# A two-layer decoder with routed experts: two token streams run half a group apart instead of side by side

**Profile.** How to read it: one execution, slowest core, us unless ns; L and a number is a source line. 1 busy time by engine, 2 the same in 40 slices (tenths; PEclk the granted TensorE clock), 3 DMA queues, 4 the chain that set the end, 5 groups by cost and what they waited for, 6 DMA issues and landing times.

```text
span 1087.5 us, 16710 instructions
## 1 busy us (share of the span) xinstructions
PE 809.4 (74%) x5848; PEld 535.5 (49%) x5892; DVE 622.6 (57%) x1896; ACT 373.3 (34%) x722; POOL 169.0 (16%) x196
## 2 busy tenths in 40 slices
PE   4877787877477476785786985679687678697897
PEld 3554554545166244253554554456435455444575
DVE  5565555655022355646566586656577657568566
ACT  2524333252024052521253632244442126353232
POOL 0027063260736201001001001000101000100100
PEclk9999999999789698966898995699897589899699
DMA  9401010000374500530000260000081000032000
GB/s 332 170 23 30 0 39 1 20 1 0 107 230 115 203 31 2 207 102 0 1 2 1 97 212 11 1 0 2 1 268 50 2 1 1 1 138 94 10 1 11
DMA packets 43167, 68.50 MB, mean 63 GB/s; under 512 B 24348, under 2 KB 33306, under 8 KB 41947
## 3 DMA queue, kind: packets, MB, share of 16 engines
q1 hardware_dynamic: 35355, 65.79, 18.5%
q0 software_dynamic: 5632, 0.77, 0.5%
q10 hardware_dynamic: 2112, 1.05, 0.3%
HBM read 39.56 MB, written 39.26 MB: 72 GB/s over the span
## 4 chain that ended last, share of the span: by engine, by line
PE 53%; DVE 26%; issue 8%; ACT 5%; POOL 4%; DMA 3%; DVEq 0%; SPq 0%; POOLq 0%; ACTq 0%
PE PS L550 10%; PE PS L544 9%; PE PS L527 7%; DVE mx L930 4%; DVE work L931 4%; PE PS L425 3%; DVE acc L1063 3%; PE PS L410 3%; DVE work L928 3%; PE PS L419 2%; PE PS L390 2%; POOL rstd L1241 2%; PE PS L319 2%; PE PS L370 2%; ACT work L669 2%
## 5 line engine op out<-in xcount | busy, mean ns | idle before, releaser
L1063 DVE SCALAR_TENSOR_TENSOR acc<-PS,gate,acc 128x128 f32<-128x128 f32 x512 | 143.9, 343 | 130.1 <-PE PS L550 130.0
L550 PEld LDWEIGHTS PS<-late,land 128*128 128x128 f32 x1024 | 144.4, 207 | 105.1 <-issue 104.2
L527 PE MATMUL PS<-warm_b,ones_b 128*128 128x512 bf16 x476 | 152.0, 419 | 27.7 <-DMA yrows<-made_rows 17.5
L550 PE MATMUL PS<-late,land 128*128 128x128 f32 x1024 | 147.8, 291 | 30.2 <-DVE acc L1063 30.2
L544 PE MATMUL PS<-xT,late 128*128 128x512 f32 x256 | 153.3, 685 | 18.8 <-ACT land L730 13.6
L1241 POOL TENSOR_TENSOR rstd<-ve,half 128x2 f32<-128x2 f32 x64 | 43.8, 701 | 794.7 <-DVE ve L832 794.7
L730 ACT ACTIVATE land<-PS 128x512 f32<-128x512 f32 x128 | 77.0, 602 | 127.9 <-PE PS L544 127.8
L1248 POOL DMA_INDIRECT taken_rows<-tab,dest x96 | 93.8, 978 | 91.8 <-DVE dest L1003 64.1
L669 ACT ACTIVATE work<-work 128x1024 f32<-128x1024 f32 x48 | 51.0, 1064 | 143.3 <-DVE work L931 143.3
L419 PE MATMUL PS<-cst,work 128*128 128x128 f32 x384 | 55.8, 292 | 38.7 <-ACT work L669 38.7
L625 ACT ACTIVATE xT<-PS 128x256 f32<-128x256 f32 x48 | 18.5, 385 | 192.0 <-PE PS L319 192.0
(11 more groups left out here) (176 smaller groups left out, 1086.6 us busy)
## 6 DMA issues: line engine op xcount, KB each, us to landing
relbuf<-big SPq DMA_DIRECT2D x16, 1016.0 KB, 4.6
work<-in_w SPq DMA_DIRECT2D x24, 352.0 KB, 5.0
big<-relbuf SPq DMA_DIRECT2D x32, 256.0 KB, 4.1
made_rows<-yrows SPq DMA_DIRECT2D x4, 1536.0 KB, 16.1
yrows<-made_rows SPq DMA_DIRECT2D x8, 768.0 KB, 7.1
ctx<-in_ctxT SPq DMA_DIRECT2D x16, 256.0 KB
late<-taken_rows SPq DMA_DIRECT2D x8, 402.0 KB, 6.9
taken_rows<-yrows SPq DMA_DIRECT2D x2, 1536.0 KB, 7.6
```

The lines of the kernel that those rows point to most:

```text
L527: mm(bank(bk), ones_b[:], warm_b[:], start=True, stop=True)
L550: last = mm(PS[:, output[(e - 1) % n], t * D:(t + 1) * D], he[:, (e - 1) % 2, t * P:(t + 1) * P], values[:, e - 1, :], start=True, stop=True)
L1063: last = V.scalar_tensor_tensor(acc[:, t, :], PS[:, output[(e - 1) % n], t * D:(t + 1) * D], gate[:, t, e - 1:e], acc[:, t, :], ALU.mult, ...
```

**Old kernel.**

| what | value |
|---|---|
| time, median of 2 runs | 1084.99 us (1082.85 to 1087.13) |
| profiled execution, its own time | 1089.28 us |
| span of the profiled execution | 1087.5 us |
| PE busy | 809.4 us (74%) |
| PE weight loads busy | 535.5 us (49%) |
| VectorE (DVE) busy | 622.6 us (57%) |
| ScalarE (ACT) busy | 373.3 us (34%) |
| GpSimd (POOL) busy | 169.0 us (16%) |
| mean granted TensorE clock, share of full | 0.874 |

**Computes.**

```python
x = _layernorm(x + _L0_attn_ref(x, ...))            # one head of 128
x = _layernorm(x + _L0_xattn_ref(x, ctx, ctx, ...)) # 16 heads of 8
x = _layernorm(x + _L0_ffn_ref(x, ...))             # routed: 6 of 64 experts, shared expert z
x = _layernorm(x + _L1_attn_ref(x, ...))
x = _layernorm(x + _L1_xattn_ref(x, ctx, ctx, ...))
x = _layernorm(x + _L1_ffn_ref(x, ...))

# inside _L1_ffn_ref
    x = _layernorm(src, ln1_g, ln1_b)
    ac = jnp.einsum('bihd,bjhd->bhij', q, k)
    bd = bd_full[:, :, jnp.arange(Ss)[:, None], rel]      # positions, shifted row by row
    att = jax.nn.softmax((ac + bd) * scale, axis=-1)
    src = src + jnp.einsum('bhij,bjhd->bihd', att, v).reshape(Bs, Ss, Ds) @ wo
    x2 = _layernorm(src, ln2_g, ln2_b)
    sel = jax.nn.sigmoid(x2 @ sel_w)
    scores, idx = jax.lax.top_k(sel, K)                   # K = 4 of 32
    gate = (jax.nn.one_hot(idx, E) * scores[..., None]).sum(-2)
    h = jax.nn.relu(jnp.einsum('bsd,edh->bseh', x2, keys))
    return src + jnp.einsum('bseh,ehd,bse->bsd', h, values, gate)
```

**Modification.**

`alternate` becomes `weave`: the piece that stream 1 issues in a turn is the one that stream 0 issued 9 turns before (stage A, groups of 18 turns) or 15 turns before (stage C, groups of 30 turns). So stage A takes 4 x 18 + 9 turns and stage C 4 x 30 + 15. The loops over groups are unrolled on every engine. Semaphores that both streams counted are now one per stream, as are the loads of the context, the loads of the routed rows and the stores of the output; the stores and loads that shift the position scores are issued per stream. GpSimd spreads the scatter over the turns of each stream, two rows' worth at a time. The experts of stage C work on one stream's two tiles at a time: matmuls with the keys have 256 columns instead of 512 and there are twice as many, each with its own weight load; the number of matmuls with the values and of accumulations stays. They are spread over 23 of the next group's 30 turns; those of the last group take two experts a turn. `hidden_bank` and `output_bank` give both streams the same two PSUM banks, until the last group. In the first turns of stages A and C the dummy matmuls of `pe_fill` are spread in the same way.

```diff
-def alternate(make, beside=None):
+def weave(chains, lag, sides=None):
+
+    turn, over, late = 0, [False] * STREAMS, [False] * STREAMS
+    while not all(over) or not all(late):
+        turns, stepped, ended = [s for s in range(STREAMS) if turn >= lag * s and not over[s]], False, []
+        here = [s for s in range(STREAMS) if turn >= lag * s]
         while turns:
-            m = turns.pop(0)
-            got = next(m, "over")
+            s = turns.pop(0)
+            got = next(chains[s], "over")
             if got == "step":
-                turns.append(m)
-                stepped = STREAMS
+                turns.append(s)
+                stepped = True
                 continue
-            if got == "over":
-                going.remove(m)
+            over[s] = got == "over"
             if not stepped:
-                along(1)
-        along(stepped)
+                ended.append(s)
+                late[s] = sides is None or next(sides[s], "over") == "over"
+        for s in here:
+            if s not in ended:
+                late[s] = sides is None or next(sides[s], "over") == "over"
+        turn += 1
...
-        MOE_BANKS = (6,), (7,)
-        LAST_BANKS = (6, 0), (7, 1)
+        def hidden_bank(g, s, e):
+
+            return 6 if g < GROUPS - 1 else (0, (3, 6)[e % 2])[s]
+
+        def output_bank(g, s, e):
+
+            return 7 if g < GROUPS - 1 else ((1, 2)[e % 2], (4, 5, 7)[e % 3])[s]
+
+        def spread(e):
+
+            return (e + 1) * MOE_TURNS // (E1 + 1) - e * MOE_TURNS // (E1 + 1)
+
+        def close(e):
+
+            return 1 if e % 2 else 0
...
+        def along(make, s, fill=None):
+
+            for turn in range(T_SECOND):
+                if fill is not None and turn + LAG_SECOND * s < T_SECOND:
+                    fill()
+                yield
+            for g in range(GROUPS):
+                last = g == GROUPS - 1
+                m = make(g, s, close if last else spread)
+                for turn in range(T_SECOND if not last else E1 // 2 + 8):
+                    next(m)
+                    yield
...
-            once(pe, L("q_ready"), u, s)
+            alone(pe, L("q_ready", s), u)
...
-            with pe.Fori(0, GROUPS) as g:
-                alternate(lambda s: pe_first(pe, g, s), pe_warm(WARM_TURNS))
+            weave([groups(lambda g, s: pe_first(pe, g, s), s) for s in range(STREAMS)], LAG_FIRST,
+                  [filled(GROUPS * T_FIRST, lambda: pe_fill(2)) for s in range(STREAMS)])
...
-        def pe_moe(pe, g, hidden, output):
+        def pe_moe(pe, g, s, plan):
...
-                    mm(bank(hidden[e % n]), keys[:, e, :], xT2[:], start=True, stop=True).then_inc(F1("he_mm"), 1)
+                    bk = hidden_bank(g, s, e)
...
+                    free(pe, bk)
+                    mm(bank(bk)[:, 0:SW], keys[:, e, :], xT2[:, tk], start=True, stop=True).then_inc(F1("he_mm", s), 1)
+                    busy[bk] = (F1("he_ready", s), n + e + 1)
                 if e:
...
+                    bk = output_bank(g, s, e - 1)
+                    pe.wait_ge(F1("he_ready", s), n + e)
+                    free(pe, bk)
+                    for t in range(ST):
+                        last = mm(bank(bk)[:, t * D:(t + 1) * D], he[:, (e - 1) % 2, SW * s + t * P:SW * s + (t + 1) * P],
                                   values[:, e - 1, :], start=True, stop=True)
-                    last.then_inc(F1("ye_mm"), 1)
+                    last.then_inc(F1("ye_mm", s), 1)
+                    busy[bk] = (F1("acc_done", s), n + e)
+                for _ in range(plan(e)):
+                    yield
...
-            pe.wait_ge(sem("y_in1"), 16)
+            pe.wait_ge(sem("y_in0"), 16)
             pe_fill(24)
-            alternate(lambda s: pe_second(pe, 0, s), pe_warm(LATE_WARM_TURNS))
-            pe.wait_ge(sem("kv_in"), 32)
-            with pe.Fori(0, GROUPS - 1) as g:
-                alternate(lambda s: pe_second(pe, g + 1, s), pe_moe(pe, g, *MOE_BANKS))
-            run_all(pe_moe(pe, GROUPS - 1, *LAST_BANKS))
+            weave([groups(lambda g, s: pe_second(pe, g, s), s) for s in range(STREAMS)], LAG_SECOND,
+                  [along(lambda g, s, plan: pe_moe(pe, g, s, plan), s, lambda: pe_fill(2)) for s in range(STREAMS)])
...
+T_FIRST, LAG_FIRST = 18, 9
+T_SECOND, LAG_SECOND = 30, 15
+MOE_TURNS = 23
```

More of the change, by code:

```diff
@@ L289, in tile, with alone, nth @@
             eng.wait_ge(name, u * (GT * per) + per * (STREAMS * t + s + 1))
+        def alone(eng, name, u, per=1):
+            eng.wait_ge(name, u * per + per)
+        def nth(eng, name, u, t, per=1):
+            eng.wait_ge(name, u * (ST * per) + per * (t + 1))
         def need_apart(eng, name, value):
@@ L304, in use_xT, with groups, filled @@
             return g * 4 + (2 * GROUPS + i)
-        MOE_BANKS = (6,), (7,)
-        LAST_BANKS = (6, 0), (7, 1)
+        def hidden_bank(g, s, e):
[6 more added lines that the diff above has]
+            return 1 if e % 2 else 0
+        def groups(make, s):
+            for g in range(GROUPS):
+                yield from make(g, s)
+                yield
+        def filled(turns, fill):
+            for _ in range(turns):
+                fill()
[3 more added lines that the diff above has]
+                if fill is not None and turn + LAG_SECOND * s < T_SECOND:
+                    fill()
+                yield
+            for g in range(GROUPS):
+                last = g == GROUPS - 1
+                m = make(g, s, close if last else spread)
+                for turn in range(T_SECOND if not last else E1 // 2 + 8):
+                    next(m)
+                    yield
         block = ctx.enter_context(nc.Block())
@@ L371, in pe_cross @@
                           wm[L.key + "v"], start=True, stop=True)
-            last.then_inc(L("v_mm"), 1)
+            last.then_inc(L("v_mm", s), 1)
             yield
             yield
-            once(pe, L("q_ready"), u, s)
+            alone(pe, L("q_ready", s), u)
             if rel is not None:
-                once(pe, L("v_ready"), u, s, per=2)
+                alone(pe, L("v_ready", s), u, per=2)
                 for t in range(ST):
@@ L384, in pe_cross @@
                         if m == 2:
-                            once(pe, L("ka_ready"), u, s)
+                            alone(pe, L("ka_ready", s), u)
                         if m == 0 or m >= 2:
@@ L401, in weighed_from @@
                 if t:
[L402 removed]
+                    nth(pe, L("o_ready", s), u, t - 1)
                 else:
[L404 removed]
+                    alone(pe, L("v_ready", s), u, per=2)
             def scores(t):
@@ L527, in pe_fill, with free @@
                 mm(bank(bk), ones_b[:], warm_b[:], start=True, stop=True)
[L529 to L533, removed]
-        def pe_moe(pe, g, hidden, output):
-            n = len(hidden)
-            pe.wait_ge(F1("sexp"), g * 2 + 2)
+        busy = {}
+        def free(pe, bk):
+            if bk in busy:
+                pe.wait_ge(*busy[bk])
+        def pe_moe(pe, g, s, plan):
+            _, tk = mine(s)
+            n = g * E1
@@ L647, in act_cross @@
             yield
-            once(a, L("k_mm"), u, s)
+            alone(a, L("k_mm", s), u)
             for hh in range(HH):
@@ L747, in _ @@
             a.wait_ge(sem("setup"), 1)
-            with a.Fori(0, GROUPS) as g:
-                alternate(lambda s: act_first(a, g, s))
+            weave([groups(lambda g, s: act_first(a, g, s), s) for s in range(STREAMS)], LAG_FIRST)
             def hidden(c):
@@ L770, in _ @@
                         scale=wgt[:, 4 * c + n:4 * c + n + 1]).then_inc(sem("yb_ready"), 1)
-            alternate(lambda s: act_second(a, 0, s))
-            with a.Fori(0, GROUPS - 1) as g:
-                alternate(lambda s: act_second(a, g + 1, s), act_moe(a, g, MOE_BANKS[0]))
-            run_all(act_moe(a, GROUPS - 1, LAST_BANKS[0]))
-            a.wait_ge(sem("out_done"), 16 * GROUPS + 16)
+            weave([groups(lambda g, s: act_second(a, g, s), s) for s in range(STREAMS)], LAG_SECOND,
+                  [along(lambda g, s, plan: act_moe(a, g, s, plan), s) for s in range(STREAMS)])
+            for s in range(STREAMS):
+                a.wait_ge(sem(f"out_done{s}"), 16 * GROUPS)
         V = nc.vector
@@ L941, in dve_cross @@
             yield
-            once(d, L("proj_mm"), u, s)
+            alone(d, L("proj_mm", s), u)
             yield from finish(tiles(bb))
@@ L1098, in _ @@
             d.wait_ge(sem("setup"), 1)
-            with d.Fori(0, GROUPS) as g:
-                ch = Chain(d, "v_chain_a", Norms(0, g, LN_FIRST))
-                alternate(lambda s: dve_first(d, ch, g, s))
+            norms = Norms()
+            chains = [Chain(d, f"v_chain{s}", norms) for s in range(STREAMS)]
+            finals = [Chain(d, f"v_final{s}", norms) for s in range(STREAMS)]
+            weave([groups(lambda g, s: dve_first(d, chains[s], g, s), s) for s in range(STREAMS)], LAG_FIRST)
```

(93 more changed lines are left out.)

300 lines of the change are left out of this document (125 added, 175 removed).

**Outcome.** Change in run time: +18.6%.

The changed kernel takes 1289.48 us (median of 2 runs, 1288.25 to 1290.71) against 1084.99 us: a ratio of 1.186, 95% interval 1.177 to 1.195. It is slower by about 204 us.

What follows compares the result with a forecast made beforehand. It took the order of work, not a full engine, to bound the kernel: both streams do the same piece together. Its terms, -60 - 34 + 27 + 15 - 9, made about -60 us: 1025 us, range 985 to 1078.

Steps and rivals of the forecast that it cites:

- The thin stretches at the end of each group go, 60 us gained: Stage C group ends, around 670, 850 and 1010 us: the lag puts one stream in its middle, gaining some 20 us each.
- 15 more turns, +27 us: Stage C: 15 more turns at about 5.2 us, less some 1.7 us in each of 30 one-stream turns, +27 us.
- the last experts -34 us: End of kernel: stream 0's last experts run beside stream 1's last 15 turns, stream 1's are half the work, -34 us.
- Twice the weight loads and hand-overs, +15 us: Stage C experts: 256 more key weight loads, mostly behind matmuls, and twice the hand-overs through two shared PSUM banks, +15 us.
- Stage A -9 us: Stage A: nine more turns cost about 11 us; overlap and a shorter scatter give some 20 back, -9 us.
- The way to the other side: Turns last as the slower piece, shared-bank hand-overs stop PE: 5.5 us a turn or worse, about 1110 us; slower: 0.10.

**Why the prediction was wrong.**

It said 1025 us, 985 to 1078, and gave 0.10 to what happened. The time is 1289.5 us.

**The main cause.** Three things, of about equal size, made the kernel slower, each measured by a run that took away one more of them. With both lags set to 0 the kernel took 1218.8 us in place of 1289.5, so running the streams apart costs 71 us. With the experts joint again on top (512 columns, one hand-over for four tiles) it took 1151.1 us, so handling them per stream costs 68 us. From there to the kernel before, 1085 to 1087 us, lie another 64 to 66 us of the rest of the rewrite. Where they are taken away in another order the shares differ: with 1 expert of 32 in three of the groups, the lag costs 113 us. By place, in us, from the profiles:

| | before | lags 0, experts joint | lags 0, experts per stream | the change |
|---|---|---|---|---|
| up to stage C | 366 | 382 | 387 | 411 |
| stream 0's first group | 141 | 142 | 144 | 119 |
| groups 2 to 4, to stream 0's last gates | 514 | 551 | 629 | 630 |
| from there to the end | 67 | 72 | 77 | 130 |

The profile in the third column is of an execution 13 to 22 us longer than that kernel's others, so some of its shares are too large by up to that. The lag's cost lies outside the groups with experts: in stage A and in the half group that stream 1 still has at the end. What the parts have in common is argued and not shown: no engine is full, what sets the time is chains of pieces that wait for each other through three in-order engines, and the change put more such pieces one behind another.

**"The thin stretches at the end of each group go, 60 us gained."** This step failed. The stretches at half clock did go: the kernel before had two of 20 us at a granted 0.50, the lower of the clock's two levels, and after the change no 20 us of groups 2 to 4 are below 0.57. But nothing was gained: with everything else of the change in place, these groups take 630 us with the lag and 629 without it (607 at the least, if all that the third column's execution is longer by lies there). Nearly all of the 116 us by which they are longer than in the kernel before are the experts' split (78 by the table) and the rest of the rewrite (37). I took the idle time of an engine for room that another stream's unlike piece fills. With nearly no experts (1 of 32) two streams side by side took 137 to 139 us for a group, with a lag of 15 turns 156, and with one of 25 turns 157 to 159. So pairing unlike pieces costs some 57 us in three groups, and with all 32 experts the lag hides roughly as much of the experts' work. Stream 0 all but alone needed 111 us from its first group to its second. That the second stream adds some 27 us in step and 46 to 48 out of step is shown. Why is argued: the order of work alternates strictly, so a turn can't end before the longer of its two chains, and the longer of two unlike turns, summed over a group, is more than the longer of two like ones. The halves of a group fit that: 53 to 55 and 84 us side by side, 78 to 79 each with a lag of 15.

**"15 more turns, +27 us, and the last experts -34 us."** Set against the kernel with lags 0, the first group is 25 us shorter and the time from stream 0's last gates to the end 52 us longer (129.6 against 77.2 us): +27, where I had -7. Stream 1's experts alone at the end take 42.5 us. I had read 75 us for all the last experts alone in the kernel before; from their gates it is 66, so 24 of the 34 us are there. The terms were of the right kind and mis-sized together by about 34 us, as the last half group of stream 1, which has stream 0's last experts beside it, takes 87 us, not the 50 or so that a single stream had in my sum.

**"Twice the weight loads and hand-overs, +15 us."** Mis-sized by over 50: undoing the split alone gave 68 us. Two half pieces cost more than one whole one. The matmuls with the keys hold PE for 200 us in place of 153, and those with the values, of the same number and size but for two tiles in a row in place of four, for 192 in place of 148 (the granted clock, 0.79 against 0.85 in those groups, is a part of it). The waits before them are 156 us in place of 49. The Trainium skill, Perfetto Trace Analysis, section Matmuls, advises larger matmuls where possible and turning independent groups through different PSUM banks, so that one is read out while the next is written. The trace agrees with the first: busy time per recorded matmul with the keys is 0.39 us for 256 columns and 0.60 for 512. The second is what this kernel couldn't do, as six of its eight banks belong to the attention. Giving each stream a half of a bank was not tried: by the Trainium skill, PSUM — Partial Sum Buffer, section PSUM bank collisions raise a hardware error, two engines must not touch one bank in the same quadrant of partitions at the same time, whatever the columns. No run here shows that.

**"Stage A -9 us."** Stage C starts 45 us later. With lags 0 it starts 15 to 21 us later in five kernels, so 24 to 30 are the lag: a group of two streams takes 75 us in place of 65 before, and the last nine turns, alone, 25. Keeping the steps of a norm together on VectorE gave back 28 us there, with the lag, so the order of those steps is about all of the lag's cost in stage A. I hadn't looked at where `weave` puts them. The other 15 to 21 are not isolated. With lags 0 VectorE waits 14.7 us for GpSimd's reciprocal roots in three groups of stage A, up to 4.4 us at a time, and 4.1 us before the change: in the second group twelve scatters in a row now stand in front of such a root, where eight did.

**The rest of the rewrite, put at nothing.** The sum had no term for it beyond stage A, and it is 64 us with lags 0 and joint experts. Placing the joint experts one every half turn left it in place (1149.4 us), so it isn't the pairs of experts in one turn. In that profile it lies for 15 us before stage C, for 3 in the first group, for 35 in groups 2 to 4 and for 6 at the end. What was seen in groups 2 to 4 is PE waiting more for ScalarE's exponential (41 us against 16) and for VectorE's norm of `o` (40 against 15). The cause stays open; the experts' closing norms, which now stand in the middle of a turn of scores, are one piece of it.

**The way to the other side.** Named as turns as long as the slower of two pieces and hand-overs that stop PE in the middle of both streams, with 1110 us and a tenth of the chances. It was the nearer account, but its price was set by holding the pace of 5.5 us a turn. The pace became 7.0 (630 us for 90 turns) and is as much without the lag, so with all the experts there it is the split and the rest of the rewrite that set it; the unlike pieces show only with the experts nearly all gone.

**What to carry to other kernels.**

Before staggering two streams, run one alone. If it takes most of the time that two take side by side (here 80%), the turns are likely bound by a chain that streams in step go through together, and a stagger has little idle time to win that isn't part of the chain; the busy shares of the engines don't show this. A stagger also costs its own turns at both ends, so it must be paid for by a faster turn: here groups 2 to 4 took 630 us with it and 629 without. A piece that is handed between three engines through one buffer is dearer in halves (68 us here), so price a split by a run before building on it; whether a second buffer would pay for it was not tried. And measure a rewrite with its new feature switched off first: here it was 64 us slower with both features off.

**What the runs showed that was not expected.**

- The experts' matmuls of 128 columns, in rows for four tiles, hold PE for 148.6 us in all; the same 1024 recorded matmuls in rows for two tiles hold it for 187 to 192 us, without and with the lags (granted clock in the groups with experts 0.82, and 0.80 and 0.79).
- The idle stretches at half clock looked like the largest loss of the kernel before and their removal was worth nothing: the mean granted clock went from 0.874 to 0.832 though no stretch of 20 us in groups 2 to 4 stayed at the lower level any more (two of 10 us still did). With the lags at 0 a stretch of 20 us at a granted 0.50 is back, and the three groups take the same time.
- Ten experts on top of 22 cost 3.2 us each in a group, the 21 before them 1.8 us each.
- Two streams out of step by 5 turns of 30 or by 15 take nearly the same time for a group, 157 to 159 and 156 us.
- Joint experts, two in one turn or one every half turn: 1151.1 and 1149.4 us, no difference.
